# Attention logits from two-batch transposed projections, row tiles of 32 and maxima moved by DMA

**Profile.** One profiled execution on the slowest core, in us unless ns is written; L12 is line 12 of the kernel. 1 busy time (PEld: TensorE's weight loads), 2 busy tenths in 40 slices (PEclk: granted clock), 3 DMA queues, 4 the chain that ended last, 5 costly groups with the idle time before them and its releaser, 6 DMA issues.

```text
span 499.0 us, 11220 instructions
## 1 busy us (share of the span) xinstructions
PE 467.2 (94%) x4048; PEld 383.0 (77%) x4048; DVE 317.8 (64%) x745; ACT 252.4 (51%) x466; POOL 210.0 (42%) x284
## 2 busy tenths in 40 slices
PE   1599999989999999999999999999999999999997
PEld 1366777767777776676788888888888888888886
DVE  4598888888888887634375645454545454545454
ACT  5668888878888888635152322222222222222221
POOL 5566665556666555248264406015042072180000
PEclk9679999999999999999999999999999999999999
DMA  9600001101000003000120100101002000000022
GB/s 277 208 23 24 24 23 28 29 24 32 24 24 23 23 24 85 3 1 5 59 66 0 64 0 6 60 0 64 0 1 63 0 0 0 0 1 1 0 69 101
DMA packets 13741, 18.20 MB, mean 36 GB/s; under 512 B 4608, under 2 KB 10368, under 8 KB 13696
## 3 DMA queue, kind: packets, MB, share of 16 engines
q1 hardware_dynamic: 11488, 17.51, 11.3%
q10 hardware_dynamic: 2208, 0.08, 0.3%
HBM read 11.30 MB, written 2.10 MB: 27 GB/s over the span
## 4 chain that ended last, share of the span: by engine, by line
PE 84%; ACT 4%; DMA 4%; DVE 2%; issue 2%; SPq 2%; POOL 1%; DVEq 0%; ACTq 0%; POOLq 0%
PE PS L1127 59%; PE PS L1218 7%; PE PS L1183 5%; PE PS L1204 5%; PE PS L1161 4%; DMA KP<-KT 3%; ACT E L617 2%; SPq L289 2%; PE PS L1116 1%; PE PS L1229 1%; ACT KT L596 1%; DMA CTX<-in_ctxT 1%; PE PS L1137 1%; PE PS L1235 1%; PE PS L1254 1%
## 5 line engine op out<-in xcount | busy, mean ns | idle before, releaser
L1033 DVE TENSOR_TENSOR SM<-SM,PS 128x512 f32<-128x512 f32 x64 | 43.8, 687 | 105.7 <-PE PS L1127 62.9
L719 ACT ACTIVATE SM<-PS 128x512 f32<-128x512 f32 x64 | 38.2, 598 | 139.4 <-PE PS L1127 139.4
L1127 PE MATMUL PS<-H2H,WH 128*128 128x512 f32 x256 | 100.4, 392 | 0.8 <-DVE SM L1033 0.8
L1127 PE MATMUL PS<-H2H,WL 128*128 128x512 f32 x256 | 100.3, 392 | 0.0
L1127 PE MATMUL PS<-H2L,WH 128*128 128x512 f32 x256 | 100.2, 391 | 0.0
L858 DVE TENSOR_REDUCE QS<-PS 128x4 f16<-128x512 f32 x128 | 87.1, 694 | 10.2 <-PE PS L1183 8.7
L617 ACT ACTIVATE E<-PS 128x512 f32<-128x512 f32 x128 | 72.8, 599 | 5.8 <-PE PS L1204 5.8
L1127 PE MATMUL PS<-WH,MH 128*128 128x256 f32 x256 | 71.7, 280 | 0.7 <-issue 0.7
L1127 PE MATMUL PS<-WH,ML 128*128 128x256 f32 x256 | 71.6, 280 | 0.0
L1127 PE MATMUL PS<-WL,MH 128*128 128x256 f32 x256 | 71.6, 280 | 0.0
L726 ACT ACTIVATE MH<-SM 128x512 fp32r<-128x512 f32 x64 | 40.2, 629 | 35.4 <-DVE SM L1033 35.3
(11 more groups left out here) (168 smaller groups left out, 819.0 us busy)
## 6 DMA issues: line engine op xcount, KB each, us to landing
WS<-in_Wexp SPq DMA_DIRECT2D x8, 768.0 KB, 4.3
KP<-KT SPq DMA_DIRECT2D x64, 64.0 KB, 2.0
X<-in_x SPq DMA_DIRECT2D x4, 512.0 KB, 8.1
out<-X SPq DMA_DIRECT2D x8, 256.0 KB, 2.2
CTX<-in_ctxT SPq DMA_DIRECT2D x1, 896.0 KB, 6.6
PW<-in_Wkv SPq DMA_DIRECT2D x1, 256.0 KB, 4.9
PW<-in_Wq SPq DMA_DIRECT2D x1, 256.0 KB, 5.1
PW<-in_Wout SPq DMA_DIRECT2D x1, 256.0 KB, 4.9
```

What stands on the lines that cost most here:

```text
L719: nc.scalar.activation(SIL[:, c, :], PS[:, c, :], ACT.Silu).then_inc(silu_done, 1)
L1033: nc.vector.tensor_tensor(MID[:, c, :], SIL[:, c, :], PS[:, 2 + c, :], ALU.mult).then_inc(m_done, 1)
L1127: last = mm(dst, s, m, start=n == 0, stop=n == len(ops) - 1)
```

**Timings so far.**

| | before |
|---|---|
| time, median of 3 runs | 499.18 us (499.13 to 499.84) |
| the profiled execution's own time | 500.8 us |
| span in the trace | 499.0 us |
| PE busy | 467.2 us (94%), 4048 matmuls |
| PE weight load busy | 383.0 us (77%) |
| DVE busy | 317.8 us (64%), 745 instructions |
| ACT busy | 252.4 us (51%), 466 |
| POOL busy | 210.0 us (42%), 284 |
| first matmul of the first logits starts | 23.35 us |
| DVE and ACT busy, 120 to 140 us | 17.41 and 17.07 of 20 us |
| DVE and ACT busy, 220 to 240 us | 7.46 and 9.72 of 20 us |

**Computes.**

```python
# _L0_xattn_ref: 32 heads of dimension 8; xn = layernorm(x), ctx is (16, 128, 128)
q = (xn @ Wq).reshape(b, n, 32, 8)
k, v = split(ctx @ Wkv, 2)              # the same shape per head
q, k = apply_axial_rope(q, pos), apply_axial_rope(k, pos)   # pairs (x1, x2) of neighbours are turned
logits = einsum('bqhd,bkhd->bhqk', q, k) / sqrt(8)
attn = einsum('bhqk,bkhd->bqhd', softmax(logits), v)
x = x + tanh(g_xattn) * (attn @ Wout + bout)
# _L0_ffn_ref: 8 experts, inner size 256, low-rank terms on two of them
x = x + tanh(g_ffn) * sum_e weights[e] * (silu(gate_e) * up_e) @ Wd_e
```

**Change tried.** Queries and keys are projected for two batches at a time with features on partitions and 256 tokens in the free dimension. The weights' columns are reordered so that a rotation's partner lies four partitions away. VectorE multiplies by a table of cosines and fetches the partners with a shuffle, GpSimd multiplies these by a table of sines and adds. The tables are made for all batches before the first step, by TensorE. High and low float16 parts are written by ScalarE and GpSimd, and six DMAs for each pair of batches put them into two tiles with 32 rows for each of four slots: 31 rows of parts, and a last row that holds -1 for keys and the maximum for queries. Logits are computed head by head with 32 rows (31 in the first pass) and 128 columns; consecutive matmuls go to different slots and to different ones of two banks. Maxima and exponentials work on both banks, 1,024 columns, in one instruction. The maxima of 16 heads are turned by one transpose, copied out and moved by one DMA into the last rows of the query tile. All loops over the batches are unrolled; the products with the values of a block are issued a block later.

```diff
--- before.py
+++ after.py
...
+    SLOTS = 4
+    UNITS = HEADS // SLOTS
+    ROWS = P // SLOTS
+    BLOCKS = 4
+    PAIRS = B // 2
+    PT = 2 * P
...
+        QK = sb("QK", [P, 2, 2, UNITS, PT], F16)
+        QT, KT = QK[:, 0], QK[:, 1]
...
+            def spread(m, S, hi, lo, T, kinds, done):
+
+                if m >= 2:
+                    sp.wait_ge(p2_ps, BLOCKS * (2 * m - 2))
+                for n, kind in enumerate(kinds):
+                    sp.wait_ge(lo if kind else hi, m + 1)
+                    sp.dma_start(T[n:P:4, m % 2].rearrange("p u n -> p (u n)"),
+                                 S[:, kind].rearrange("p c n -> p (c n)")).then_inc(done, 16)
+
+            def spread_q(m):
+
+                sp.wait_ge(q_hi, m + 1)
+                spread(m, Q16, q_hi, q_lo, QT, (0, 0, 1), q_dma)
+
+            def spread_k(m):
+
+                sp.wait_ge(k_hi, m + 1)
+                spread(m, K16, k_hi, k_lo, KT, (0, 1, 0), k_dma)
+
+            def spread_max(b, half):
+
+                sp.wait_ge(mT_sb, 2 * b + half + 1)
+                sp.dma_start(QT[ROWS * (2 * half + 1) - 1:ROWS * (2 * half + 2):ROWS, (b // 2) % 2, :, toks(b)],
+                             MT[:, half, :]).then_inc(m_dma[half], 16)
...
+        def rotate(eng, ops, m, W, Rt, terms, turn, rot):
+
+            eng.wait_ge(terms, 2 * (m + 1))
+            ops.tensor_tensor(W, W, SIN[:, PT * m:PT * (m + 1)].unsqueeze(1).to_broadcast([P, 2, PT]),
+                              ALU.mult).then_inc(turn, 1)
+            eng.wait_ge(turn, m + 1)
+            ops.tensor_tensor(Rt, Rt, W, ALU.add).then_inc(rot, 1)
+
+        def low16(eng, ops, m, Rt, S, hi, lo, dma):
+
+            eng.wait_ge(hi, m + 1)
+            if m:
+                eng.wait_ge(dma, 48 * m)
+            ops.tensor_tensor(S[:, 1], Rt, S[:, 0], ALU.subtract).then_inc(lo, 1)
...
+            def m_evac(b, half):
+                act.wait_ge(mT_ps, 2 * b + half + 1)
+                if b:
+                    act.wait_ge(m_dma[half], 16 * b)
+                nc.scalar.activation(MT[:, half, :], TB16[0:2 * UNITS, 0:P], ACT.Copy).then_inc(mT_sb, 1)
+
+            def exps(b, k):
+                n = BLOCKS * b + k
+                act.wait_ge(p2_ps, n + 1)
+                if n >= 2:
+                    act.wait_ge(av_ps, n - 1)
+                nc.scalar.activation(E[:, k % 2, :], LT.rearrange("p a n -> p (a n)"), ACT.Exp,
+                                     scale=SCALE).then_inc(exp_done, 1)
...
+            SWAP = [p ^ 4 for p in range(32)]
...
+            def rope(m, bank, ready, Rt, W, lo, terms):
+
+                dve.wait_ge(ready, m + 1)
+                dve.wait_ge(tab_sb, m + 1)
+                if m:
+                    dve.wait_ge(lo, m)
+                nc.vector.tensor_tensor(Rt, bank.rearrange("p (c n) -> p c n", c=2),
+                                        COS[:, PT * m:PT * (m + 1)].unsqueeze(1).to_broadcast([P, 2, PT]),
...
-                nc.vector.tensor_tensor(db[:, :, :, 0], src[:, :, :, 1], nsin.to_broadcast([P, HEADS, 4]),
-                                        ALU.mult).then_inc(terms, 1)
-                nc.vector.tensor_tensor(db[:, :, :, 1], src[:, :, :, 0], sin.to_broadcast([P, HEADS, 4]),
-                                        ALU.mult).then_inc(terms, 1)
...
+                nc.vector.stream_shuffle(W.rearrange("p c n -> p (c n)"), bank, SWAP).then_inc(terms, 1)
+
+            def row_max(b, k):
+                dve.wait_ge(p1_ps, BLOCKS * b + k + 1)
+                half, part = divmod(k, 2)
+                nc.vector.tensor_reduce(MX[:, b % 2, half, :, 4 * part:4 * (part + 1)],
+                                        LM.rearrange("p j (u n) -> p j u n", u=4), AX_X, ALU.max).then_inc(max_done, 1)
...
+            def tables(m):
...
+                for a in range(2):
+                    for b in range(2):
+                        for h in range(SLOTS):
+                            last = mm(TABLE_BANK[m % 2][ROWS * h:ROWS * (h + 1), PT * a + P * b:PT * a + P * (b + 1)],
+                                      TRIG[:, a, 2 * m + b, :], ID[:], start=True, stop=True)
+                last.then_inc(tab_ps, 1)
...
-            def transpose16(S, lo, hi, done, bank=TB16):
-                for g in range(lo, hi):
-                    last = nc.tensor.transpose(bank[:, P * g:P * (g + 1)],
-                                               S[:, QUAD * g:QUAD * (g + 1), :].rearrange("p h r -> p (h r)"), ID16[:])
-                last.then_inc(done, 1)
...
-            def logits(b, u, par):
-
-                if u == 0:
-                    pe.wait_ge(kp_dma, 16 * QUAD * (b + 1))
-                    pe.wait_ge(qT_sb, b + 1)
-                if has(b, 1) or u >= 2:
-                    pe.wait_ge(max_done, UNITS * b + u - 1)
-                mm(LM[u % 2].rearrange("p (a n) -> p a n", a=QUAD), QTA[par][:, u, :], KP[:, par, :, u, :],
-                   start=True, stop=True).then_inc(p1_ps, 1)
...
+            def heads(b, k):
+
+                m = (b // 2) % 2
+                for u in range(4 * (k % 2), 4 * (k % 2) + 4):
+                    for j in range(2):
+                        h = ROWS * (2 * (k // 2) + j)
+                        yield j, slice(P * (u % 4), P * (u % 4 + 1)), h, (m, u, toks(b))
+
+            def logits(b, k):
+
+                if k == 0:
+                    if b % 2 == 0:
+                        pe.wait_ge(k_dma, 48 * (b // 2 + 1))
+                        pe.wait_ge(q_dma, 48 * (b // 2 + 1))
+                if BLOCKS * b + k:
+                    pe.wait_ge(max_done, BLOCKS * b + k)
+                for j, cols, h, at in heads(b, k):
+                    rows = slice(h, h + ROWS - 1)
+                    last = mm(LM[:, j, cols], QT[(rows, *at)], KT[(rows, *at)], start=True, stop=True)
+                last.then_inc(p1_ps, 1)
...
+                nc.tensor.transpose(TB16[0:2 * UNITS, 0:P], MX[:, b % 2, half].rearrange("p j u -> p (j u)"),
+                                    ID16[:]).then_inc(mT_ps, 1)
...
+            def logits_t(b, k):
+
+                if k % 2 == 0:
+                    pe.wait_ge(m_dma[k // 2], 16 * (b + 1))
+                if b == 0 and k == 0:
+                    pe.wait_ge(d_neg, 32)
+                if BLOCKS * b + k:
+                    pe.wait_ge(exp_done, BLOCKS * b + k)
+                for j, cols, h, at in heads(b, k):
+                    rows = slice(h, h + ROWS)
+                    last = mm(LT[:, j, cols], KT[(rows, *at)], QT[(rows, *at)], start=True, stop=True)
+                last.then_inc(p2_ps, 1)
```

More of the change, by code:

```diff
@@ L227, in flamingo_kernel @@
+        m_dma = [sem(f"m_dma{i}") for i in range(2)]
         p2_ps, exp_done, av_ps = sem("p2_ps"), sem("exp_done"), sem("av_ps")
@@ L244, in flamingo_kernel, with q_pair, k_pair, h_pair @@
         block = ctx.enter_context(nc.Block())
-        def pipeline(eng, step):
-            for i in range(-2, B):
-                step(i, i % 2)
         def live(b):
-            return not isinstance(b, int) or 0 <= b < B
+            return 0 <= b < B
+        def q_pair(i):
+            return (i + 3) // 2 if i % 2 and i + 3 < B else None
+        def k_pair(i):
+            return (i + 2) // 2 if i % 2 == 0 and i + 2 < B else None
+        def h_pair(i):
+            return (i + 4) // 2 if i % 2 == 0 and i + 4 < B else None
+        def n_pair(i):
+            return (i + 5) // 2 if i % 2 and i + 5 < B else None
+        def h2_pair(i):
+            return (i - 3) // 2 if i % 2 and i >= 3 else None
+        def toks(b):
+            return slice(P * (b % 2), P * (b % 2 + 1))
         @block.sync
@@ L276, in _ @@
             sp.dma_start(RW[:], Wr.rearrange("(k p) e -> p k e", p=P)).then_inc(d_late, 16)
[L277 to L289, removed]
+            sp.wait_ge(qk_zeroed, 2)
@@ L297, in load_low_rank, with step @@
                     sp.dma_start(LORA_B[:, n], c.rearrange("l r f -> r l f")).then_inc(d_lora, 16)
[L299 to L302, removed]
-                    load_low_rank()
-            pipeline(sp, step)
+            def step(i):
+                if live(i):
+                    spread_max(i, 1)
+                if k_pair(i) is not None:
+                    spread_k(k_pair(i))
+                if live(i + 1):
+                    spread_max(i + 1, 0)
+                if q_pair(i) is not None:
+                    spread_q(q_pair(i))
+                if i == B - 3:
+                    load_low_rank()
+            spread_q(0)
+            spread_k(0)
+            for e in range(2):
+                sp.dma_start(WS[:, e, :], Wexp[EXPERT[e]]).then_inc(d_ws[e], 16)
+            for i in range(-1, B):
+                step(i)
             sp.wait_ge(lora_ps, 3 * NL)
@@ L510, in router @@
                 did(nc.gpsimd.tensor_tensor(gt, gt, eq, ALU.add))
+                if between is not None:
+                    norm2(between[1])
                 pool.wait_ge(r_dve, rd + 1)
@@ L529, in router @@
                 assert cnt[0] == rp + 21
```

(197 more changed lines are left out.)

901 lines of the change are left out of this document (367 added, 534 removed).

**Forecast.** The prediction took TensorE's matmuls to bound the attention steps, with VectorE and ScalarE close behind. 16 steps times 1.8 us saved gave 29 us, and 499.2 less 29 gave 470 us, range 457 to 487.

**Outcome.** Slower: a run takes 2.2% more time than it did.

The changed kernel took 510.26 us (507.04 to 513.16, 4 runs) against 499.23 us before (499.13 to 499.84, 4 runs): 1.0217 times the time before, interval 1.0136 to 1.0298. It is slower by 2.2%, where 470 us (457 to 487) and so a faster kernel had been forecast. The profiled execution took 512.87 us, with a span of 511.1.

What follows compares the result with a forecast made beforehand.

Steps and rivals of the forecast that it cites:

- 16 steps of attention, each 1.8 us shorter: Attention steps: each was to fall from 11.61 us to about 9.8 us, 29 us in all.
- The experts' part is not touched: Kernel part behind attention: claimed to be left alone by the change, with no time added to the sum.
- The start should take about as long as before: Start, with its tables and six spreading DMAs: claimed to take about as long as before, with no time added.
- A step of about 9.8 us: Attention step after the change: expected at about 9.8 us, against 11.61 us before.
- the single pair of banks: Logits blocks in a step: neither pair doubled, so each waits for the exponential before it, costing some of TensorE's saving; unsized.
- the 9.5 to 10.1: TensorE in an attention step: expected at 9.5 to 10.1 us if matmuls in different row slots do not overlap.
- The feared way to the slower side: Steps: unhidden weight loads, 64 small row tiles at 0.1 us each, step 12.2 us, kernel 509 us; chance of slower 0.10.
- near 8 us with overlap: TensorE in an attention step: expected near 8 us if matmuls in different row slots overlap.
- The DMA of the maxima: Twice a step: about 2.0 us, with transpose, copy and queue just fitting inside half a step of 4.5 to 5 us.

**Why the prediction was wrong.**

The forecast was 470 us by one sum: 16 steps of attention, each 1.8 us shorter, give 29 us, and the two ends of attention cost nothing. The kernel took 510.26. In the traces the steps gave 12.8 us (15 of the 16 are measured) and not 29, the start lost 15.6 and the hand-over to the experts 9.3: three errors of 16.2, 15.6 and 9.3 us, 41 in all. The main cause of the slower time is at the ends, which lost 24.9 us, where the steps gained 12.8. For the hand-over a run shows it: with that part alone put right, the change is faster than the kernel before. The start's loss is the larger one, and runs show only a part of its cause.

- **"The experts' part is not touched": false.** The change normalises each batch one step later, so that the last two are left for the hand-over, and there GpSimd, which works in order, does the last one only after 8.2 us of the router's work. TensorE waited 7.7 us for it, at 231.8 us of the span, and ran at a granted clock of 0.50 until 247 us. With the two normalisations alone put in front of that work, the part of the span behind attention fell from 293.1 to 281.6 us, and the kernel took 495.92 us, 0.9905 times the time before (0.9889 to 0.9922), where the change as made is at 1.0217 (1.0136 to 1.0298). The change had handed a pair of batches to the router's work where a single one had stood.

- **"The start should take about as long as before": false.** The first logits began at 31.72 us and not at 23.35. By the traces 2.7 of these 8.4 us passed before TensorE's first instruction, which waited for a DMA of an identity matrix until 12.88 us (10.20 before). Another 4.9 went into tables, two batches' projections, rotation and splitting, and 0.7 into the spreading DMAs. No run tested this split. Up to there the granted clock of the changed kernel was 1.00. Then, in a stretch in which TensorE was busy 2.3 of every 5 us, it fell to 0.50 (1.2 GHz) from 36 to 59 us. With 36 matmuls of unused output in the gaps it stayed at 1.00 (2.4 GHz), and the first batch's output was evacuated at 51.8 us in place of 56.0; it was 40.4 before the change, although that kernel had its own 14 us at 0.50. So 4.2 us are shown to go with the clock. The Trainium skill, "TensorE: Matmul & The Clock Gate", section "What's actually happening", says that low activity throttles the array's clock and activity releases it; these two runs agree. A better order of the start's instructions brought 1.4 us in the trace and nothing in the time.

- **"A step of about 9.8 us": too low, by the wait.** The 15 steps took 162.0 us in the profiled run, 10.8 each; before it was 174.8, 11.65 each. So the steps gave 12.8 us. Before the change TensorE was busy 114.0 of 120 us, 11.1 us a step; after, 103.0 of 120, 9.3 a step. Its work shrank by 1.8 us, as the forecast had it, and this part of the sum was right. But its idle time rose from 6.0 to 17.0 us in 120, from 0.6 to 1.5 us a step: 9.3 us of work with the old 0.6 of waiting would have been 9.9. In the run whose clock stayed up near the start the 15 steps took 156.6 us, 10.4 each, with 8.7 of work and 1.7 of waiting, so the waiting is not the clock's.

- **Which wait took the gain.** The prediction named it, the single pair of banks of each kind of logits, of which a block must be read before the next is written. But its step of 9.8 us lay within the 9.5 to 10.1 that it gave TensorE's work alone, so that this wait had next to nothing in the sum. TensorE now waits 7.3 us in 120 for VectorE's maxima and 6.6 for ScalarE's exponentials, 13.9 together, where it waited 5.3 for exponentials and not at all for maxima. With the hand-over put right, halving the columns of the maximum took the time from 0.9905 to 0.9820 of that before, by about 4 us; the wait for maxima nearly went, and that for exponentials grew to 13.9 us, from 8.6. Leaving out GpSimd's multiplications in the rotation, 2.5 us in each pair of steps, or the wait for the maxima's DMA, moved the steps no more than they move from run to run with the clock (156.6 to 162.0 us). How much a second pair of banks would return stays open: all eight banks are in use, and it wasn't tried.

- **The feared way to the slower side did not happen, and its 509 us came true by luck.** It was that small row tiles would cost 0.1 us each because their weight loads show, and that a step would take 12.2 us. They cost 0.029 and 0.041 us, less than the 0.055 of full-height ones, and a step took 10.8. The Trainium skill, same page, section "The mechanism" of "Part 3: Packing small matmuls — row/col tiling", says that weight loads for another row group overlap matmuls under way; the trace agrees, with loads of 0.10 us under matmuls that follow each other after 0.029. The forecast's "near 8 us with overlap" for TensorE's work was still too low against 9.3.

- **The DMA of the maxima** was rightly judged to fit: without the wait for it the steps took 157.9 us, no better than the 156.6 of a run that waits.

**What to carry to other kernels.**

When a software pipeline is rearranged, cost its first output and its hand-over by themselves, with the order of every in-order engine written out: here the middle gained 12.8 us and the two ends lost 24.9. A stall of TensorE can cost more than itself: here the granted clock was 0.50 until 7.5 us behind it, and 7.7 us of waiting cost 11.5. And a shorter instruction stream on the busiest engine can come back as waits for those that read its output: with one pair of banks for each kind of block, TensorE's work fell by 1.8 us a step and its waiting rose by 0.9.

**What the runs showed of the hardware that I had not expected.**

- The changed kernel's time spreads over 6 us (507.04 to 513.16) where the kernel before spread over 0.7 beside it (0.5 and 3.2 us beside the experiments), and it goes with the mean granted clock: 0.952 and 0.956 in the two runs near 507 us, 0.939 and 0.946 in the two near 513. The runs with the new order at the end spread over 3 to 6 us too.
- The clock also fell to 0.50 from 184 to 193 us of the changed kernel, after four microseconds in which TensorE was busy for 3.4, and from 180 to 190 us in the run with the better start. Why it fell there and not elsewhere in the steps stays open.

```profile
180.00:185.00 5.00, 4.36 (x70) 0.77 0.19 65
185.00:190.00 5.00, 5.00 (x71) 0.50 0.02 4
```

- The first look of the critical chain led astray: GpSimd's work stood in it for 9.3 us of a pair of steps (22.4 us long there), and taking 2.5 us of it away moved the steps by no more than they move from run to run. That several chains of nearly equal length stood side by side would explain it, but was not shown.
